# Two expert passes written out tile by tile, with the table of a pass read into registers ahead of it

## What was changed

The loops are gone: each engine's program holds every tile of a pass, one after the other. SyncE, TensorE and ScalarE read all 39 entries of their table into registers ahead of the first tile of a pass, in loads of at most 20 entries. VectorE and GpSimd, which read no table, are written out as well. What is done for a tile, its waits and the ring sizes are the same.

```diff
+PER_LOAD = 20
@@ entries
-            _, values = nc.values_load_multi_w_load_instructions(
-                table[0:1, bass.ds(first + k * width, n)], engines=[eng.engine], min_val=0, max_val=top,
-                skip_runtime_bounds_check_because="VectorE clamps every entry to this range")
+            values = []
+            for at in range(first, first + n, PER_LOAD):
+                _, loaded = nc.values_load_multi_w_load_instructions(
+                    table[0:1, bass.ds(at + k * width, min(PER_LOAD, first + n - at))],
+                    engines=[eng.engine], min_val=0, max_val=top,
+                    skip_runtime_bounds_check_because="VectorE clamps every entry to this range")
+                values.extend(loaded)
             return values
@@ tiles
-        def tiles(eng, first, end, step, table=None, k=0, ahead=0):
-            def turn(t0, i, n):
-                loaded = []
-                def entry(j):
-                    if not loaded:
-                        loaded.extend(entries(eng, table, k, t0 + ahead, n))
-                    return loaded[j]
-                for j in range(n):
-                    step(t0 + j, i + (first + j) // RING, (first + j) % RING, lambda j=j: entry(j))
-            loops = (end - first) // RING
-            with eng.Fori(0, loops) as i:
-                turn(i * RING + first, i, RING)
-            rest = first + loops * RING
-            if rest < end:
-                turn(rest, loops, end - rest)
+        def tiles(first, end, step, of=None, ahead=0):
+            for t in range(first, end):
+                step(t, t // RING, t % RING, None if of is None else of[t + ahead])
@@ SyncE
-                first = entries(sp, table_row, ps.k, 0, RING)
+                row_of = entries(sp, table_row, ps.k, 0, EXPERT_TILES)
...
-                tiles(sp, RING, EXPERT_TILES, step, table_row, ps.k)
+                tiles(RING, EXPERT_TILES, step, row_of)
@@ GpSimd
-                tiles(pool, 0, EXPERT_TILES, step)
+                tiles(0, EXPERT_TILES, step)
@@ TensorE
-                first = entries(pe, table_expert, ps.k, 0, 4)
+                expert_of = entries(pe, table_expert, ps.k, 0, EXPERT_TILES)
...
-                last = EXPERT_TILES - 2 - (EXPERT_TILES - 2 - 3) % RING
-                tiles(pe, 3, last, step, table_expert, ps.k, ahead=-1)
-                left = entries(pe, table_expert, ps.k, last - 1, EXPERT_TILES - last + 1)
-                for n, t in enumerate(range(last, EXPERT_TILES)):
-                    step(t, t // RING, t % RING, lambda n=n: left[n], ahead=t + 2 < EXPERT_TILES)
+                tiles(3, EXPERT_TILES, step, expert_of, ahead=-1)
@@ ScalarE
-                first = entries(act, table_expert, ps.k, 0, 6)
+                expert_of = entries(act, table_expert, ps.k, 0, EXPERT_TILES)
...
-                tiles(act, 4, EXPERT_TILES - 2, step, table_expert, ps.k, ahead=2)
+                tiles(4, EXPERT_TILES - 2, step, expert_of, ahead=2)
@@ VectorE, for step1 and step2
-            tiles(dve, RING, EXPERT_TILES, step1)
+            tiles(RING, EXPERT_TILES, step1)
```

More of the change, by code:

```diff
@@ L403, in _ @@
                     sp.wait_ge(passes[0].row_read, EXPERT_TILES)
-                for t, row in enumerate(first):
-                    load_rows(t, 0, t, row)
+                for t in range(RING):
+                    load_rows(t, 0, t, row_of[t])
                 def step(t, turn, j, row):
-                    row = row()
                     sp.wait_ge(ps.row_read, t - RING + 1)
                     load_rows(t, turn, j, row)
-                tiles(sp, RING, EXPERT_TILES, step, table_row, ps.k)
+                tiles(RING, EXPERT_TILES, step, row_of)
             for j in range(RING):
@@ L620, in _, with step @@
                     turn_rows(0, t + 2)
-                    layer2(t - 1, t - 1, first[t - 1], fresh=True)
-                def step(t, turn, j, expert, ahead=True):
+                    layer2(t - 1, t - 1, expert_of[t - 1], fresh=True)
+                def step(t, turn, j, expert):
                     layer1(t, j)
-                    if ahead:
+                    if t + 2 < EXPERT_TILES:
                         turn_rows(turn + (j + 2) // RING, (j + 2) % RING)
-                    layer2(t - 1, (j - 1) % RING, expert())
-                last = EXPERT_TILES - 2 - (EXPERT_TILES - 2 - 3) % RING
-                tiles(pe, 3, last, step, table_expert, ps.k, ahead=-1)
-                left = entries(pe, table_expert, ps.k, last - 1, EXPERT_TILES - last + 1)
-                for n, t in enumerate(range(last, EXPERT_TILES)):
-                    step(t, t // RING, t % RING, lambda n=n: left[n], ahead=t + 2 < EXPERT_TILES)
+                    layer2(t - 1, (j - 1) % RING, expert)
+                tiles(3, EXPERT_TILES, step, expert_of, ahead=-1)
                 t = EXPERT_TILES - 1
-                layer2(t, t % RING, left[-1])
+                layer2(t, t % RING, expert_of[t])
             pe.wait_ge(passes[1].o_read, EXPERT_TILES)
@@ L774, in _ @@
                     act.wait_ge(table_done, 2)
-                first = entries(act, table_expert, ps.k, 0, 6)
-                turned(0, 0, first[0])
-                turned(1, 1, first[1])
+                expert_of = entries(act, table_expert, ps.k, 0, EXPERT_TILES)
+                turned(0, 0, expert_of[0])
+                turned(1, 1, expert_of[1])
                 for t in range(4):
                     relu(t, t, fresh=t < 2)
-                    turned(t + 2, t + 2, first[t + 2])
+                    turned(t + 2, t + 2, expert_of[t + 2])
                     if ps.k == 1 and t >= 2:
@@ L786, in step @@
                     if expert is not None:
-                        turned(t + 2, (j + 2) % RING, expert())
+                        turned(t + 2, (j + 2) % RING, expert)
                     if ps.k == 1:
                         deviation(t - 2, (j - 2) % RING)
-                tiles(act, 4, EXPERT_TILES - 2, step, table_expert, ps.k, ahead=2)
+                tiles(4, EXPERT_TILES - 2, step, expert_of, ahead=2)
                 for t in range(EXPERT_TILES - 2, EXPERT_TILES):
@@ L1087, in _ @@
                 step2(t, 0, t, fresh=True, behind=min(t, 2))
-            tiles(dve, RING, EXPERT_TILES, step2)
+            tiles(RING, EXPERT_TILES, step2)
             t = EXPERT_TILES
```

## The program it belongs to

```python
xn = _layernorm(x, axis=-1)
s = attention(xn)                       # projections, Haar decomposition, products, inverse, W_out
# mixture of experts, TOP_K = 2, E = 8, hidden width 256, ALPHA = 0.5
gate_weights = softmax(xn @ gate_W + gate_b)
topk_vals, topk_idx = jax.lax.top_k(gate_weights, TOP_K)
boost = xn
for i in range(TOP_K):
    eo = selected_expert(boost, topk_idx[:, :, i])   # relu(boost @ W1[e] + b1[e]) @ W2[e] + b2[e]
    outs.append(eo)
    if i < TOP_K - 1:
        boost = boost + ALPHA * eo
fused = sum(topk_vals[:, :, i:i + 1] * outs[i] for i in range(TOP_K))
x + s * silu(_layer_norm(xn + fused, ln_gamma, ln_beta))
```

## Where the time went without the edit

| what | us |
|---|---|
| time, median of 3 runs (lowest to highest) | 231.75 (231.31 to 232.04) |
| the profiled execution, first to last instruction (its span) | 229.6 |
| TensorE matmuls busy | 175.8 (77%) |
| ScalarE busy | 136.1 (59%) |
| VectorE busy | 134.8 (59%) |
| GpSimd busy | 117.9 (51%) |
| chain that ended last: TensorE / issue / ScalarE / VectorE / GpSimd | 25% / 24% / 14% / 13% / 9% |
| first pass, first row load landed to last scatter begun | 63.8 to 129.9 |
| second pass, the same | 134.5 to 204.4 |
| TensorE idle just before its first matmul of the first / second pass | 4.4 / 2.7 |
| ScalarE idle just before its first copy of transposed rows, first / second pass | 5.2 / 3.8 |

### One profiled run, no edit

How to read it: one execution, slowest core, us unless ns; L and a number is a source line. 1 busy time by engine, 2 the same in 40 slices (tenths; PEclk the granted TensorE clock), 3 DMA queues, 4 the chain that set the end, 5 groups by cost and what they waited for, 6 DMA issues and landing times.

```text
span 229.6 us, 5269 instructions
## 1 busy us (share of the span) xinstructions
PE 175.8 (77%) x1134; PEld 143.7 (63%) x1135; DVE 134.8 (59%) x731; ACT 136.1 (59%) x455; POOL 117.9 (51%) x124
## 2 busy tenths in 40 slices
PE   7846789999387968697897859868889698895800
PEld 2545689766076957686797449757779687652400
DVE  3898952775614434245355405867949577944890
ACT  2577832455255948569297537785929578684510
POOL 1005777777305656646366600575746557663730
PEclk9979655899859999889799967999979799999755
DMA  7996111157133444425242062353434433107951
GB/s 206 287 288 174 53 63 47 63 167 220 43 87 84 133 127 116 144 71 139 81 116 90 9 178 51 107 154 86 134 103 113 124 103 85 34 0 230 274 180 49
DMA packets 34871, 27.64 MB, mean 120 GB/s; under 512 B 5638, under 2 KB 32147, under 8 KB 34854
## 3 DMA queue, kind: packets, MB, share of 16 engines
q1 hardware_dynamic: 29750, 18.41, 30.7%
q0 software_dynamic: 4144, 8.50, 10.7%
q10 hardware_dynamic: 960, 0.55, 0.8%
HBM read 15.05 MB, written 13.77 MB: 125 GB/s over the span
## 4 chain that ended last, share of the span: by engine, by line
PE 25%; issue 24%; ACT 14%; DVE 13%; POOL 9%; DMA 7%; ACTq 3%; SPq 1%; POOLq 0%; DVEq 0%
PE bank L591 12%; PE bank L601 8%; POOL rows L435 7%; ACT hid L758 7%; ACT et L751 3%; DVE stats L817 3%; PE bank L584 2%; DMA row_in<-rows 2%; ACTq L301 2%; PE bank L537 1%; DMA x<-in_query 1%; DMA z<-z_by_token 1%; ACT w L749 1%; DVE moments L821 1%; DVE rows L836 1%
## 5 line engine op out<-in xcount | busy, mean ns | idle before, releaser
L601 PE MATMUL bank<-w_sb,hid 128*128 x312 | 54.9, 303 | 12.6 <-issue 11.7
L758 ACT ACTIVATE hid<-bank,w 128x128 f32<-128x128 f32 x156 | 50.0, 383 | 24.3 <-PE bank L591 24.0
L591 PE MATMUL bank<-et,w 128*128 128x128 f32 x312 | 58.1, 314 | 7.7 <-ACT et L751 7.5
L445 POOL DMA_INDIRECT z_by_token<-row_out,place x39 | 38.9, 998 | 35.6 <-DVE row_out L1060 25.0
L601 PEld LDWEIGHTS bank<-w_sb,hid 128*128 128x128 f32 x312 | 45.0, 208 | 16.7 <-issue 16.0
L445 POOL DMA_INDIRECT rows<-row_out,place x39 | 37.9, 972 | 32.7 <-DVE row_out L1022 27.9
L591 PEld LDWEIGHTS bank<-et,w 128*128 128x128 f32 x312 | 46.5, 214 | 12.1 <-ACT et L751 9.9
L435 POOL DMA_INDIRECT rows<-rows,slot x32 | 31.4, 980 | 27.4 <-DVE slot L890 18.2
L749 ACT ACTIVATE w<-w_all 128x258 f32 x78 | 34.3, 440 | 11.9 <-issue 11.9
L584 PE MATMUL bank<-consts_sb,row_in 128*128 128x128 f32 x78 | 23.4, 300 | 7.4 <-DMA row_in<-rows 7.3
L751 ACT ACTIVATE et<-bank 128x128 f32<-128x128 f32 x78 | 23.1, 296 | 9.1 <-PE bank L584 9.0
(11 more groups left out here) (111 smaller groups left out, 283.2 us busy)
## 6 DMA issues: line engine op xcount, KB each, us to landing
row_in<-rows SPq DMA_DIRECT2D x39, 129.0 KB, 2.1
row_in<-rows SPq DMA_DIRECT2D x39, 66.0 KB, 1.9
z<-z_by_token SPq DMA_DIRECT2D x8, 256.0 KB, 4.8
out<-z SPq DMA_DIRECT2D x8, 256.0 KB, 2.2
x<-in_query SPq DMA_DIRECT2D x3, 512.0 KB, 7.2
rows<-pad_sb SPq DMA_DIRECT2D x9, 129.0 KB, 3.1
w_all<-in_w SPq DMA_DIRECT2D x1, 1024.0 KB, 8.6
rows<-row_out,place POOLq DMA_INDIRECT x39, 2.7
```

What stands on the lines that cost most here:

```text
L445: pool.indirect_dma_start(out=dst[:, :], out_offset=bass.IndirectOffsetOnAxis(ap=place[j][:, 0:1], axis=0), in_=row_out[j][:, 0:width], in ...
L591: mm = pe.matmul(cols(ps_h[j % 2], c), cols(w1[j % 4], c), et[j % 2][:, :], start=True, stop=True)
L601: pe.matmul(o, cols(hid[j % 2], c), w2[:, bass.ds(expert * 2 * P + c * P, P)], start=(c == 0), stop=False)
L758: ins = act.activation(cols(hid[j % 2], c), cols(ps_h[j % 2], c), ACT.Relu, bias=w1[j % 4][:, H + c:H + c + 1])
```

## Timing with the edit

New time over old: 0.9175, so faster.

The changed kernel takes 211.66 us (median of four, 211.34 to 212.15) against 231.53 us before (230.68 to 232.04): the ratio of the two medians is 0.914, and the comparison of the runs puts it at 0.9175, 95% interval 0.912 to 0.923. The profiled execution took 211.34 us and has a span of 209.1 us, against 229.6 us.

What follows compares the result with a forecast made beforehand. The prediction took a TensorE-ScalarE tile chain, stopping every eight tiles, to bound both passes. Savings of 10.7 and 8.8 us in the passes and 2 us between them, together 21.5 off 231.75, gave about 210 us, range 204.5 to 216.

Steps and rivals of the forecast that it cites:

- The stops go: In both expert passes, TensorE's 1.34 us and ScalarE's 1.28 us stops every eight tiles were expected to disappear.
- 39 reads ahead of a pass are hidden: Ahead of a pass, the reads were counted as hidden while TensorE and ScalarE wait for row loads (4.4 and 5.2 us idle).
- GpSimd becomes the limit, at 1.28 us for a tile: In the passes, GpSimd's 0.97 us scatter plus 0.31 us pause was to set the pace, slower than TensorE's 1.11 us.
- Each pass's gain: First to last scatter of a pass: 10.7 us saved in the first pass, 8.8 us in the second.
- 2 us off the stretch between the passes: The 14.43 us stretch between the passes holds the second pass's first turn and was to lose 2 us.
- Nothing else moves: The tail behind the last scatter, 25 us, was expected to stay; no saving was counted outside the passes and their stretch.
- The way to the other side: In the passes, instruction-supply stops recur in straight code and reads cost 6.2 us ahead of each: about 236 us; slower 0.05.

## Afterwards

### Why the prediction was right

The time was forecast at 210 us and came out at 211.66. That the sum fits so well is in part luck: the two passes gave 2.7 us more than forecast, the stretch between them 2.2 us less, and the other stretches grew by 1.5 us. The main cause is shown: the register reads that TensorE and ScalarE made for every eight tiles, in the middle of the chain of a tile. With the hardware loops kept and only those reads taken out of the turns (the same work, though most tiles then use another expert's weights), the kernel took 209.55 us against 231.24 before, all of the gain. The trace before has the reads at 1.76 us (ScalarE) and 1.96 us (TensorE) in the median.

- *The stops go.* Right. The prediction blamed reads and branch together; the reads carry it. With everything written out and the reads left in place the kernel still took 223.9 us, and with TensorE's reads alone left in the loops 221.0 and 224.9 us, with ScalarE's alone 213.5 us. The prediction put ScalarE's stop about four tiles' work behind TensorE's; in the trace before, two to three tiles lie between them, which changes nothing in its sum. The loop matters only in company with the reads: it makes a turn of the first pass 0.3 to 0.5 us longer, and in the trace before TensorE came out of four of eight stops at 1.2 GHz, in the trace of written-out tiles with the same reads out of one. Turns behind such a stop were 0.8 and 1.2 us longer before and not longer in the other trace, so how the loop's share divides is not shown. The branch itself lasts 0.05 us on ScalarE and 0.21 us on TensorE. The Trainium skill, "Runtime: NRT & Kernel Launch", section "Instruction fetch mechanics", says that a taken branch whose target lies outside the fetched pages stalls for a fetch, and gives that as a reason to unroll. The run with the loops kept and the reads gone shows no such stall on the critical path here.
- *39 reads ahead of a pass are hidden.* Right. From the last scatter of the sort to the first of the first pass it takes 10.27 us, 10.42 before.
- *GpSimd becomes the limit, at 1.28 us for a tile.* Right: 1.278 us in the first pass and 1.302 us in the second, where 1.28 and an estimated 1.31 were forecast. A fill behind each scatter that costs 0.19 us of GpSimd's time made the passes 14.5 us longer in sum. This is why the gain is not the sum of the stops: eight tiles need 8 x 1.11 = 8.9 us on TensorE and 8 x 1.28 = 10.2 us on GpSimd, so the last 1.3 us of a turn's stops were never there to be won.
- *Each pass's gain.* 10.7 and 8.8 us were forecast, 11.6 and 10.6 came. Too low, because time was allowed for filling the pipeline (1.5 us in the second pass; in the first, a third scatter that stays 3.48 us behind the first, now 2.55), and GpSimd runs without a gap from its first scatter on.
- *2 us off the stretch between the passes.* This is the term that was mis-sized: 14.43 us became 14.61. The forecast was that this stretch holds the second pass's first turn with its stops. In the trace before, TensorE's read there ends while the array is still busy with its queue, at 1.2 GHz until 140.44 us, and leaves 0.17 us of idle; ScalarE's stop begins at 143.53 us, when the row of the first scatter is written (143.46). With only TensorE and ScalarE changed the stretch was 12.88 us, and with the loops kept and only the reads gone 12.95, so part of the 2 us can be had. The traces show two differences from the changed kernel. In those two TensorE is back at its full clock 3.6 and 3.8 us after its first transpose of the pass, in the changed kernel after 6.0 us; from that transpose to the first scatter it takes 8.4 us against 9.6. Where the clock came back as early (3.8 and 3.9 us) but TensorE's reads were left in place, it took 9.6 us too. And the first transpose comes 4.5 to 4.6 us behind the last scatter in the five kernels where SyncE keeps its loop, 5.0 us in the three where SyncE is written out. Neither was isolated by a run.
- *Nothing else moves.* The tail did not (25.22 to 25.51 us). The part ahead of the last scatter of the sort, which the change does not touch, was 1.38 us longer in the profile after. The granted clock of its first 20 us was 0.78, and 0.91 before; that this is the cause was not tested.
- *The way to the other side*, that the stop is instruction supply and recurs in straight code, fell: the changed kernel's chain has ten tiles in a row without a stop. Its price for the reads, in proportion to the entries, was also too high: the two reads of 20 and 19 entries take 2.95 to 3.40 us together ahead of a pass, not 6.2.

### What to carry to other kernels

When an engine reads registers from memory inside a loop, look at the queue's own instructions in the trace: the read, not the branch, was the price here, and it must be paid where the engine waits anyway. Before adding up what stops are worth, find the next limit; here the scatter engine needed 1.28 us per tile and capped the gain. Of the 22 us won without any reads in the turns, ScalarE's reads alone cost 4 (213.53 against 209.55 us) and TensorE's alone 11 or more (221.04 and 224.94 us). Unrolling all engines was not needed: two of five gave all of the gain.

### What was not expected of the hardware

The reads are not long because they stand in a busy engine. Eight entries take 1.75 to 1.98 us on ScalarE and 1.94 to 2.25 us on TensorE in the turns of the kernel before. In the kernel with the loops kept and these reads taken out of the turns, the eight are read ahead of a pass (on TensorE once at 60.83 us, when it soon stands idle for rows, from 61.14 to 64.19 us), and take 1.78 and 1.86 us on ScalarE and 1.96 and 2.00 us on TensorE. They are the longest of these reads in its trace (the others there have six entries on ScalarE, four or five on TensorE):

```profile
L301 PEldq TENSOR_LOAD <-table_expert x6: 368/1234/1998, 60.3 to 117.2; - x6
L301 ACTq TENSOR_LOAD <-table_expert x4: 752/1397/1859, 59.3 to 114.7; - x4
```

Nor does the number of entries set the length. In the kernel before, eight entries take 0.53 to 0.68 us on SyncE in its turns, five on TensorE 1.32 and 1.41 us, six on ScalarE 0.76 and 1.05 us, four on TensorE 0.34 and 0.52 us; after the change 19 or 20 entries take 1.26 to 1.84 us on ScalarE and TensorE. What goes with the length is the entry at which a read begins. In the kernels before and after, reads that begin at a multiple of four (0, 8, 16, 20, 24, 32) took 0.06 to 0.18 us for an entry, the others (2, 6, 10, 14 and so on, 34, 38) 0.22 to 0.29 us. No run moved the first entry of a read and nothing else, and in the turns the short reads are SyncE's and the long ones the other two engines', so whether the start is the cause is open.

The shortest reads, of one entry on ScalarE, take 0.29 us; the Trainium skill, "DMA: Bandwidth & Descriptors", section "Latency and other measured facts", gives about 0.6 us as the floor of such a load, which the trace does not bear out.

TensorE's clock can fall after a stop of 1.91 us (0.72 on average in the 6 us around it) and stay full after one of 2.11 us (1.00), in the same pass of the same execution.
